# Row attention in four 64x64 tiles with an accumulated residual, and another order of the opening

### Which function is being tuned?

```python
# block 0: shifted 8x8 window attention, 2 heads of 32
x = x + L0(gn(x))     # roll, windows of 64 tokens, qkv = xw @ W_qkv + b_qkv
                      # softmax(q k^T * scale + rel_pos bias, masked) @ v @ W_out + b_out, roll back
# block 1: attention along each image row of 64 tokens, sigmoid in place of softmax
def L1(x):
    f = einsum('bhwc,ck->bhwk', x, Wf) + bf           # k = 8
    g = einsum('bhwc,ck->bhwk', x, Wg) + bg
    h = einsum('bhwc,co->bhwo', x, Wh) + bh
    return einsum('bhij,bhjo->bhio', sigmoid(einsum('bhik,bhjk->bhij', f, g)), h)
x = x + L1(gn(x))
# gn: 32 groups of 2 channels, mean and variance over the image and the 2 channels
```

### What does the change do?

In the row attention g is no longer spread over zeros by row pair and h no longer by token half: h stays in token order, moved by one VectorE operation instead of two, and the matmuls of gate_scores and gate_values become 64x64 tiles of which four lie side by side. The residual is transposed into the bank where gate_values then adds its products; ScalarE's move of the residual and VectorE's addition become one VectorE copy. ScalarE moves f and g one chunk further ahead (i+2), behind gates(i). The group norm of the second pair comes at i = 1 and 2 of that loop. In the opening TensorE starts four fillers as soon as the identity is there and has fewer between chunks, ScalarE issues half of the first x transfers, GpSimd issues those of the table and clears g later, the norm's steps are fewer, and VectorE takes half of the first q and k, the values of chunk 1 and the normalizing of chunk 2.

```diff
 # sync / scalar: the first four x chunks are issued by both (SHARED = 4)
-                for dram, sbuf in pieces(x_rows, x_in[i % SLOTS], i // ROWS, loaded(i) % ROWS):
+                for dram, sbuf in pieces(x_rows, x_in[i % SLOTS], i // ROWS, loaded(i) % ROWS, (0,) if i < SHARED else (0, 1)):
 # gpsimd
+            for dst, src in table:
+                pool.dma_start(dst, src).then_inc(table_in, 16)
...
+            pool.wait_ge(gn_step, GN_STEPS)
             for u in range(UNROLL):
                 pool.memset(g_bd[u][:], 0.0).then_inc(g_cleared, 1)
-                pool.memset(h_bd[u][:], 0.0).then_inc(h_cleared, 1)
 # tensor
-            pe.wait_ge(made, MADE)
+            pe.wait_ge(made_step, 4)
...
+            keep_warm(4)
             for i in range(ROWS):
                 if i >= 4:
                     pe.wait_ge(xt_moved, i - 3)
                 transpose_x(i)
-                keep_warm(2)
-            keep_warm(5)
+                keep_warm(1)
+            keep_warm(4)
...
-            transpose_x(ROWS)
-            keep_warm(5)
+            for i in (ROWS, ROWS + 1):
+                transpose_x(i)
+            keep_warm(2)
...
             def gate_scores(i):
                 pe.wait_ge(fg_moved, FG_PARTS * (i + 1))
...
                 for s in range(2):
-                    for p in range(2):
-                        for q in range(2):
-                            last = pe.matmul(gates[q * W:(q + 1) * W, s, p], g_bd[i % 2][:, p, s, q], f_bd[i % 2][:, s, q],
-                                             start=True, stop=True)
+                    for m in range(2):
+                        for p in range(2):
+                            q, rows = (m + p) % 2, slice(p * HALF, (p + 1) * HALF)
+                            last = pe.matmul(gate_bank[q * W:(q + 1) * W, p, s * P:(s + 1) * P], g_bd[i % 2][rows, s, q],
+                                             f_bd[i % 2][rows, s, q].rearrange("k b i -> k (b i)"), start=True, stop=True)
             def transpose_residual(i):
                 if i:
                     pe.wait_ge(y_ready, i)
                 else:
                     pe.wait_ge(x1_done, X1_PARTS * CHUNKS)
+                for p in range(2):
+                    for q in range(2):
+                        at = i * T + (2 * p + q) * P
+                        pe.matmul(y_bank[:, q, p * P:(p + 1) * P], image[:, at:at + P], ident[:, :], start=p == 0, stop=False,
+                                  is_transpose=True, skip_group_check=True)
             def gate_values(i):
                 pe.wait_ge(gate_ready, i + 1)
+                pe.wait_ge(h_moved, i + 1)
                 for p in range(2):
                     for b in range(2):
-                        for s in range(2):
-                            last = pe.matmul(y[s * W:(s + 1) * W, p, :, b], gate_t[i % 2][:, s, b, p], h_bd[i % 2][:, s, p, b],
-                                             start=True, stop=True)
+                        for m in range(2):
+                            for q in range(2):
+                                s, rows = (m + q) % 2, slice(q * HALF, (q + 1) * HALF)
+                                at = p * P + b * C
+                                last = pe.matmul(y_bank[s * W:(s + 1) * W, q, at:at + C], gate_t[i % 2][rows, p, s, b],
+                                                 h_tok[i % 2][rows, s, p, b], start=False, stop=p == 1 and b == 1,
+                                                 skip_group_check=True)
 # tensor, the loop of the row attention
             for i in range(1, CHUNKS):
                 if i + 1 < CHUNKS:
                     project_h(i + 1)
                 gate_values(i)
                 if i + 2 < CHUNKS:
                     project_fg(i + 2)
                 if i + 1 < CHUNKS:
                     gate_scores(i + 1)
                     transpose_residual(i + 1)
+                if i == 1:
+                    pe.wait_ge(h_moved, 3)
+                    group_moments(1, 1)
+                if i == 2:
+                    pe.wait_ge(gn_step, GN_STEPS * 3 + 5)
 # scalar, the row attention
-            act.preload_act_table(ACT.Sigmoid)
             move_o(i - 1)
             move_fg(1)
+            act.preload_act_table(ACT.Sigmoid)
             gates(0)
             move_o(i)
-            move_residual(0)
             move_fg(2)
-            gates(1)
-            move_residual(1)
-            act.preload_act_table(ACT.Sqrt)
-            group_root(1, 1)
-            act.preload_act_table(ACT.Sigmoid)
-            for i in range(2, CHUNKS):
+            for i in range(1, CHUNKS):
                 gates(i)
-                if i + 1 < CHUNKS:
-                    move_fg(i + 1)
-                move_residual(i)
+                if i + 2 < CHUNKS:
+                    move_fg(i + 2)
+                if i == 2:
+                    act.preload_act_table(ACT.Sqrt)
+                    group_root(1, 1)
+                    act.preload_act_table(ACT.Sigmoid)
 # vector
             def finish(i):
                 dve.wait_ge(y_done, i + 1)
...
-                dve.tensor_tensor(y, y_bank[:, :], y, ALU.add).then_inc(y_ready, 1)
+                dve.tensor_copy(y_out[i % 2][:].rearrange("s (p q) b c -> s q p (b c)", q=2),
+                                y_bank[:, :, 0:T // 2].rearrange("s q (p x) -> s q p x", p=2)).then_inc(y_ready, 1)
```

More of the change, by code:

```diff
@@ L63, in shifted_window_then_row_attention, with pieces @@
     out_rows = out.rearrange("b (rp two) w c -> b (two w) rp c", two=2)
-    def pieces(dram, sbuf, pair, row):
+    def pieces(dram, sbuf, pair, row, batches=(0, 1)):
         half = RP // 2
         spans = [(RP * row - half, 0, RP)] if row else [(RP * ROWS - half, 0, half), (0, half, half)]
-        for b in range(2):
+        for b in batches:
             for src, dst, n in spans:
@@ L130, in shifted_window_then_row_attention @@
         stats = [sb(f"stats{n}", [P, CHUNKS, 6]) for n in range(2)]
[L131 to L134, removed]
+        mean_var = [sb(f"mean_var{n}", [P, PAIRS, 3]) for n in range(2)]
+        group_mean = [sb(f"group_mean{n}", [P, PAIRS]) for n in range(2)]
+        group_sq = [sb(f"group_sq{n}", [P, PAIRS, 2]) for n in range(2)]
         group_std = [sb(f"group_std{n}", [P, PAIRS]) for n in range(2)]
         rstd = [sb(f"rstd{n}", [P, PAIRS]) for n in range(2)]
-        shift = [sb(f"shift{n}", [P, PAIRS]) for n in range(2)]
         x_in = [sb(f"x_in{n}", [P, RP, 2, C]) for n in range(SLOTS)]
@@ L155, in shifted_window_then_row_attention @@
         f_bd = [sb(f"f_bd{u}", [P, 2, 2, 2, W]) for u in range(2)]
-        g_bd = [sb(f"g_bd{u}", [P, 2, 2, 2, W]) for u in range(2)]
-        h_bd = [sb(f"h_bd{u}", [P, 2, 2, 2, 2, C]) for u in range(2)]
+        g_bd = [sb(f"g_bd{u}", [P, 2, 2, W]) for u in range(2)]
+        h_tok = [sb(f"h_tok{u}", [P, 2, 2, 2, C]) for u in range(2)]
         gate_t = [sb(f"gate_t{u}", [P, 2, 2, 2, W]) for u in range(2)]
@@ L390, in group_moments @@
                 g = PAIRS * n + p
-                pe.wait_ge(gn_step, GN_STEPS * g + 3)
-                pe.matmul(gn_bank[n][p][:, 0:2], pair_avg[:, :], moments[n][:, p], start=True, stop=True).then_inc(gn_summed, 1)
+                pe.wait_ge(gn_step, GN_STEPS * g + 2)
+                pe.matmul(gn_bank[n][p][:, 0:3], pair_avg[:, :], mean_var[n][:, p], start=True, stop=True).then_inc(gn_summed, 1)
             def keep_warm(n):
@@ L428, in scores @@
                 pe.wait_ge(k_moved, HEADS * (i + 1))
-                if i:
+                if i == 0:
+                    pe.wait_ge(qk0_moved, 1 + HEADS)
+                else:
                     pe.wait_ge(s_moved, 2 * i)
-                    pe.wait_ge(v_moved, 2 * (i + 1))
+                    if i >= 2:
+                        pe.wait_ge(v_moved, 2 * i)
                 pe.nop(nofuse=True)
@@ L464, in weigh_values @@
             def weigh_values(i, half):
-                pe.wait_ge(v_moved, 2 * i + 2)
+                if i == 0:
+                    pe.wait_ge(ones_set, 2 * V_BUFS)
+                if i == 1:
+                    pe.wait_ge(v1_moved, 2)
+                else:
+                    pe.wait_ge(v_moved, 2 * (i if i else 1))
                 pe.wait_ge(exp_done, 2 * i + half + 1)
@@ L496, in project @@
                 last.then_inc(proj_done, 1)
-            transpose_x(ROWS)
-            keep_warm(5)
+            for i in (ROWS, ROWS + 1):
+                transpose_x(i)
+            keep_warm(2)
             pe.wait_ge(w_qkv_landed, W_QKV_LANDED)
             queries_keys(0)
-            transpose_x(ROWS + 1)
+            for i in (ROWS + 2, ROWS + 3):
+                pe.wait_ge(xt_moved, i - 1)
+                transpose_x(i)
             scores(0)
@@ L530, in _ @@
                 if i in (GN_X, GN_X1):
-                    pe.wait_ge(gn_step, GN_STEPS * (1 if i == GN_X else 2) + 4)
+                    pe.wait_ge(gn_step, GN_STEPS * (1 if i == GN_X else 2) + 5)
                 weigh_values(i, 0)
```

(125 more changed lines are left out.)

69 lines of the change are left out of this document (28 added, 41 removed).

### What does the profiler show before the change?

How to read it: one execution, slowest core, us unless ns; L and a number is a source line. 1 busy time by engine, 2 the same in 40 slices (tenths; PEclk the granted TensorE clock), 3 DMA queues, 4 the chain that set the end, 5 groups by cost and what they waited for, 6 DMA issues and landing times.

```text
span 203.7 us, 6305 instructions
## 1 busy us (share of the span) xinstructions
PE 182.6 (90%) x2620; PEld 148.1 (73%) x2620; DVE 145.8 (72%) x333; ACT 147.8 (73%) x253; POOL 70.7 (35%) x120
## 2 busy tenths in 40 slices
PE   1996497999999899999999988879899999999992
PEld 1985375778867687787777766657788888888871
DVE  0379465697799677977779988957975785775751
ACT  2342779768769966688666995685978878878871
POOL 8988054663364446644566314400000000000000
PEclk9999999999999999999999999999999999999999
DMA  6979900000000000000000000000123322323324
GB/s 130 212 149 208 177 5 13 8 0 3 0 3 3 0 3 3 0 3 3 5 0 3 3 0 3 0 3 0 40 68 73 85 55 71 75 67 72 86 55 103
DMA packets 35916, 9.12 MB, mean 45 GB/s; under 512 B 35888, under 2 KB 35888, under 8 KB 35888
## 3 DMA queue, kind: packets, MB, share of 16 engines
q1 hardware_dynamic: 35408, 8.60, 19.5%
q10 hardware_dynamic: 288, 0.12, 0.3%
q0 software_dynamic: 192, 0.00, 0.1%
HBM read 4.52 MB, written 4.19 MB: 43 GB/s over the span
## 4 chain that ended last, share of the span: by engine, by line
PE 68%; DVE 14%; ACT 12%; issue 2%; DMA 2%; POOL 1%; POOLq 0%; SPq 0%; DVEq 0%
PE s_bank L438 7%; PE o_bank L584 7%; PE pt_bank L460 7%; PE qk_bank L551 7%; PE s_bank L560 6%; PE o_bank L473 6%; PE qk_bank L420 6%; PE s_bank L450 5%; PE o_bank L570 3%; PE pt_bank L494 3%; PE o_bank L484 2%; ACT v_bd L671 2%; DVE image L863 2%; PE o_bank L385 2%; PE s_bank L396 2%
## 5 line engine op out<-in xcount | busy, mean ns | idle before, releaser
L365 POOL TENSOR_TENSOR scores_s<-scores_s,row_max 128x512 f32<-128x512 f32 x32 | 32.8, 1045 | 49.3 <-DVE row_max L844 49.3
L926 DVE TENSOR_TENSOR h_bd<-qk_bank,bias_h 64x512 f32<-64x512 f32 x32 | 22.1, 689 | 16.4 <-PE qk_bank L551 15.9
L839 DVE TENSOR_TENSOR scores_s<-s_bank,score_bias 128x512 f32<-128x512 f32 x32 | 20.6, 686 | 18.2 <-PE s_bank L438 18.1
L661 ACT ACTIVATE q_t<-qk_bank,bias_qs 128x512 f32<-128x512 f32 x16 | 11.0, 688 | 19.8 <-PE qk_bank L420 19.8
L359 POOL TENSOR_SCALAR xn<-image,rstd,shift 128x32 f32<-128x32 f32 (+1 forms) x42 | 19.8, 487 | 9.7 <-PE o_bank L450 8.1
L664 ACT ACTIVATE k_bd<-qk_bank,bias_k_bd,head_mask 128x512 f32<-128x512 f32 x32 | 23.1, 776 | 0.0
L460 PE MATMUL pt_bank<-ident,scores_s 128*128 128x128 f32 x128 | 20.6, 284 | 2.7 <-ACT image L645 1.2
L473 PEld LDWEIGHTS o_bank<-v_bd,probs_t 128*64 128x64 f32 x512 | 17.7, 137 | 7.4 <-issue 5.0
L473 PE MATMUL o_bank<-v_bd,probs_t 128*64 128x66 f32 x512 | 21.6, 227 | 0.0
L678 ACT ACTIVATE probs_t<-pt_bank 128x512 f32<-128x512 f32 x32 | 17.9, 608 | 4.9 <-PE pt_bank L460 4.8
L460 PEld LDWEIGHTS pt_bank<-ident,scores_s 128*128 128x128 f32 x128 | 13.8, 142 | 9.2 <-issue 6.1
(11 more groups left out here) (104 smaller groups left out, 338.0 us busy)
## 6 DMA issues: line engine op xcount, KB each, us to landing
x_in<-in_x_dram SPq DMA_DIRECT2D x28, 128.0 KB, 3.3
out_dram<-y_out SPq DMA_DIRECT2D x28, 128.0 KB, 2.1
x_in<-in_x_dram SPq DMA_DIRECT2D x8, 64.0 KB, 2.7
out_dram<-y_out SPq DMA_DIRECT2D x8, 64.0 KB, 2.4
rel_run<-in_L_conv_rel_pos_dram ACTq DMA_DIRECT2D x4, 28.2 KB
bias_qkv<-in_L_conv_b_qkv_dram POOLq DMA_DIRECT2D x6, 0.2 KB, 3.4
w_qkv_bd<-in_L_conv_W_qkv_dram SPq DMA_DIRECT2D x2, 48.0 KB, 2.6
bias_fg<-in_L_conv_bf_dram SPq DMA_DIRECT2D x4, 0.0 KB
```

The source lines that it names most:

```text
L365: pool.tensor_tensor(p, p, row_max[i % 2][:, half].unsqueeze(2).to_broadcast([P, NW, Q]), ALU.subtract).then_inc(s_shifted, 1)
L926: dve.tensor_tensor(h_bd[i % 2][half].rearrange("j s p b q c -> j (s p b) q c")[:, :, q], h_bank[half, :].rearrange("p (n c) -> p n c", c= ...
```

### What were the times without the change?

| what | value |
|---|---|
| median of three runs | 205.39 us |
| profiled execution, and its span | 205.43 us, 203.7 us |
| busy: TensorE, VectorE, ScalarE, GpSimd | 182.6, 145.8, 147.8, 70.7 us |
| opening: first x transposed from | 4.58 us |
| opening: first queries and keys on TensorE from | 21.43 us |
| two moves of k on ScalarE in the opening (L664 x2, the chain) | 1.35 us |
| row attention: mean of gate_scores, gate_values on TensorE (16 pieces each, the chain) | 0.89, 1.02 us |

### Faster or slower?

New time over old: 1.008, so slower.

The changed kernel takes 207.46 us (median of 20 runs, 205.82 to 208.4) beside 205.44 us for the kernel before (20 runs): the ratio is 1.008, with a 95% interval of 1.0058 to 1.0102. The profiled execution took 207.91 us, its span is 206.1 us instead of 203.7 us, and its mean granted clock of TensorE 0.977. Six of the twenty executions have a mean granted clock of 0.990 to 0.992 and took 205.82 to 206.47 us, the other fourteen have 0.976 to 0.983 and took 206.96 to 208.4 us, and the profile of the kernel before shows 1.000, so that the two profiles differ by 2.4 us where the medians differ by 2.0 us.

What follows compares the result with a forecast made beforehand. The prediction took a serial chain to bound most of the opening, TensorE the middle, and a ScalarE-TensorE ring the changed row attention: 205.4 - 3.5 + 2.8 - 0.2 - 2.4 + 0.2 = 202.3 us, range 198.5 to 206.5.

Steps and rivals of the forecast that it cites:

- a ring closes and eats the savings: Row attention: gates, gate_values, project_fg and four moves form a loop no shorter than the old 3.82 us, so TensorE idles.
- the strongest way to slower: Row attention: weight loads hold gate_values' 32 pieces at 1.1 us, turn 4.3 us, kernel about 208 us; chance of slower 0.17.
- The ring at 3.84 us a turn: Row attention: gates 0.60, gate_values about 0.65, project_fg 0.43, moves 2.06, gaps 0.1 us, against the old 3.82.
- The two table loads at +2.8 us: Row attention at i = 2: two loads of 1.28 us each, with the root, fall into the loop of waits: +2.8 us.
- The opening at -3.5 us: Opening's serial chain: 4.5 us gained if nothing else blocks VectorE; 3.5 us remain in the likeliest case.
- The start of the ring at -0.2 us: Start of the row attention's loop: costs about 1 us, less 1.2 us for a table load leaving the chain.
- the end at -2.4: End of the row attention: no fg moves stand before the last gates, which saves 2.4 us.
- Five terms: Whole kernel: the summands -3.5, +2.8, -0.2, -2.4 and +0.2 us, added to 205.4 us.

### Why was the prediction wrong?

It forecast 202.3 us (198.5 to 206.5) with 0.77 for faster; the change made the kernel slower, 207.46 beside 205.44 us. The main cause is a ring, a loop of waits between two engines that closes once a turn, in the row attention: ScalarE's moves of f and g for chunk i+2 stand ahead of gates(i+1) and need project_fg(i+2), which stands behind gate_values(i) on TensorE, which needs gates(i). It takes 4.01 us a turn where TensorE alone held the old loop at 3.82 us, and so the tiles' savings on TensorE (busy 182.6 to 175.9 us) become waits. With ScalarE's order alone put back (f and g of chunk i+1 behind gates(i)) the turn is 3.42 us and the kernel 196.87 us; with project_fg put ahead of gate_values alone it is 3.57 us and 199.95 us; with the order alone added to the kernel before, that takes 232.61 us.

- **That a ring closes and eats the savings: right.** The forecast summed gates, gate_values, project_fg and the four moves, and these are the pieces of the measured chain, in that order. gate_values was put at 0.65 us and took 0.69; its 32 pieces of 64 columns were not held by their weight loads at 1.1 us, which had been the strongest way to slower. The time ended on that side by another way. Outside the ring, gate_scores was to be halved by the four tiles; it fell from 0.89 to about 0.6 us.
- **The ring at 3.84 us a turn: mis-sized, it is 4.01, and this is one of the steps that failed.** project_fg was taken as 0.43 us from a dense stretch of the kernel before. In the ring it takes 0.61 us, and these 0.18 us are the error; the other pieces came out within 0.1 us and nearly cancel. Most of the 0.18 us is not the wait for the result. With ScalarE's order put back, where nothing waits for project_fg, its four pieces still take 0.58 us in a dense stretch; with the order alone added to the kernel before, where ScalarE does wait for them, they take 0.46 us. So some 0.03 us come with the wait, and 0.15 us with what else changed on TensorE around the same four pieces. It is not the 64x64 tiles ahead of them: with project_fg put ahead of gate_values it stands behind 128x128 pieces and takes 0.58 us too. The tiles behind it and the banks are left; which of them it is was not tried. Over the thirteen turns the ring at 4.01 us costs 2.4 us more than the old turns, instead of 0.2. The Trainium skill, TensorE: Matmul & The Clock Gate, Back-to-back issue gap and Single matmul latency, tells apart the spacing of matmuls in a stream and the latency until one has drained. The trace of the kernel before agrees, with 0.89 us for gate_scores in a dense stretch and 1.12 us where the last gates waited for it, but for project_fg that is the smaller part.
- **The two table loads at +2.8 us: right for what they last, but their after-effect was missed; it stood in the forecast at nothing.** The turn with them was 3.09 us longer than the old one, 2.9 of that beyond the ring. TensorE stood 3.55 us, and in the next 5 us its granted clock was 0.66, which stretched the next turn to 4.66 us, 0.65 more than the ring's, and the one after it by 0.16. With the loads left out this clock was 1.00 and the row attention 3.4 us shorter. The Trainium skill, ScalarE: Activation LUTs, What ACT_TABLE_LOAD costs, gives a load about 1283 ns and a drain of about 1380 ns more with each switch. The trace agrees with the first, at 1.28 us, and not with the second: the operations behind the two loads began 0.02 and 0.01 us after them.
- **The opening at -3.5 us: the direction was right, the size unsafe.** VectorE's tiny product took 2.79 us beside GpSimd's memsets and takes 0.47 us now that these are elsewhere; no run moved the memsets alone. But TensorE waited 1.16 us for an x transfer, and the first queries and keys ran at the low clock, 1.99 us instead of 1.09. Why it was low is not shown: in other runs with the same opening they took 1.99 us behind a wait of 0.97 us and 1.09 us behind one of 1.11. In that profile the opening brought 2.1 us up to the last queries and keys; the same opening brought 2.6, 3.4 and 4.3 us in three other profiles.
- **The start of the ring at -0.2 us, the end at -2.4: too small and too large.** From the last queries and keys to gate_values(1) it was 0.8 us less. From gates(14) to VectorE's last copy it was 4.2 instead of 6.3 us, 2.1 less and near the forecast. But 0.7 us of that lie ahead of gate_values(14), and 0.55 us are given back behind the last copy, where the span ran on for 3.60 instead of 3.05 us, so that from gate_values(14) to the end only 0.84 us remain. Why the span ran on for longer is open.
- **The range: too narrow.** Five terms, each good to half a microsecond or more, stood against a net of -3.1 us. The errors were, of the span: ring +2.2, end +1.6, opening +1.4, clock +0.8, loads +0.1, start -0.6. Together they are the 5.5 us between the -3.1 us forecast and the +2.4 us measured.

### What carries over to other kernels?

When an operation is moved ahead by one more iteration on one engine, walk the whole ring that it closes with the in-order queue of the other engine, and compare its length with the turn that the busiest engine needs: cutting the longest engine's work brings nothing once a ring is longer. Take a step inside such a ring at the time until its result is seen, and among the neighbours that it will have, not at its spacing in a dense stream of the old kernel: project_fg cost 0.43 us there and 0.61 us in the ring. A one-time stop inside a ring costs more than it lasts if TensorE comes out of it at the low clock: here 0.8 us more, behind a wait of 3.55 us.

### What did the runs show of the hardware?

GpSimd's normalizing of the window chunks was rewritten from multiply and add to subtract and multiply, with the same shapes. Groups by line on the page after the change:

```profile
L362 POOL TENSOR_SCALAR xn<-image,group_mean,rstd 128x32 f32<-128x32 f32 (+1 forms) x39 | 36.0, 936 | 1.4 <-DVE rstd L823 1.4
```

One instruction takes 936 ns on the mean, beside 487 ns before (42 of them, 19.8 us). By shape it is 1864 instead of 719 ns for 128x448 and 471 instead of 371 ns for 128x32. It cost the kernel nothing that can be seen, as the later turns of the window attention stayed at 6.4 us on TensorE, but it used up 16 us of GpSimd's slack. Spans on GpSimd are rough, and whether the operations or the order of operands make the difference was not tried.
